# Linear-attention products of a conv-attention-MoE kernel: queries times key-value matrix on two 64-row tiles of TensorE, each head's numerators beside its denominator

## The chip, the cores and the metric

The kernel runs on one NeuronCore of a Trainium2 chip. The metric is the device time of one execution in microseconds (us). Engines by their names in the profile: PE is TensorE's matmul, PEld TensorE's weight load, DVE VectorE, ACT ScalarE, POOL GpSimd, SP SyncE.

## The reference, cut to what matters

The image has 4 batches, 128 channels and 16 x 16 points, so 1024 tokens of 128 channels. Two linear attentions follow one another, and a dense mixture of 8 experts closes the kernel (72 steps of matmuls, over half of the time). In both attentions a key-value matrix is built per head and then multiplied by the queries; one more value, constant 1, gives the denominator:

```python
# first attention: 32 heads of 8 (16 of qkv itself, 16 of the convolved qkv)
v = jnp.pad(v, ((0, 0), (0, 0), (0, 1), (0, 0)), constant_values=1.0)
vk = jnp.einsum('bhdn,bhen->bhde', v, k)
out = jnp.einsum('bhde,bhen->bhdn', vk, q)
out = out[:, :, :-1] / (out[:, :, -1:] + EPS)
...
# second attention: 8 heads of 16
kv = jnp.einsum('bhnd,bhne->bhde', k, v)
k_sum = k.sum(axis=-2)
z = 1.0 / jnp.maximum(jnp.einsum('bhnd,bhd->bhn', q, k_sum), EPS)
out = jnp.einsum('bhnd,bhde,bhn->bhne', q, kv, z)
```

## The kernel before, in words

Every engine has an instruction list written out by hand, in the order in which it runs; semaphores join them. There is no scheduler. Tokens are cut into two halves of 512 (`hf`, four 128-token tiles `t` each, NH = 2, TH = 4), so that one PSUM bank of 512 fp32 columns holds one half.

Stages, with the times of the profiled execution: loads and the q, k, v projection; a 5 x 5 depthwise convolution, of q on DVE (24 operations at L649, `dacc`) and of k and v on PE (800 matmul records on 32 x 32 tiles, L774), up to about 45.6 us; turning of k and v (L852), the first attention and its projection up to about 61 us; first normalization and second attention up to about 80 us; the experts from there to the end.

For the first attention there are four units, `UNITS0`: (set `s` of heads, half `hf`), in the order (0,0), (1,0), (0,1), (1,1). A unit goes through three engines:

- PE: `products` builds the key-value matrix of a batch from `k0T`/`k1T` and `v0T`/`v1T` (129 columns: 128 values and one column of ones), for set 0 in `vk0`, amid the convolution, for set 1 in `vk1`.
- DVE: `mask` (L534) multiplies it by a block-diagonal mask, 128 columns wide (L537), and spreads the ones column over 16 head columns (L538). Result: `vk_m`, 144 columns.
- PE: `attention(n)` (L869) multiplies four tiles of queries by it: four matmuls of 128 rows by 144 columns, two into each of two banks.
- ACT: `denominators` (L407) takes the 16 denominator columns of each tile; DVE: `divide` (L546) takes the reciprocal (L549) and multiplies (L554); PE: `attention_turn` transposes the result (L785); ACT copies it (L413); PE: `project`.

PE's order around it is: `vk1(0)`, `attention(0)`, `attention(1)`, `vk1(1)`, `attention_turn(0)`, `residual0(0)`, `attention_turn(1)`, `project(0,0)`, `attention(2)`, `project(0,1)`, `attention(3)`, `attention_turn(2)`, `residual0(1)`, `project(1,0)`, `attention_turn(3)`, `normed(0)`, `project(1,1)`.

The second attention has two units, the halves: `key_values` (129 columns), `mask_kv` (L602, two operations, L608 and L609), `attend` (L920, four matmuls of 136 columns), `divide1` (L612: maximum L615, reciprocal L617, product L620, which writes `o1` into the space of `v0T`), `attend_turn`. An fp32 matmul of the program is two matmul records and two load records in the trace, a transpose one of each.

Of the kernel before, what the change touches and what calls it, by code (L numbers as in the profile page):

```python
# [35 lines left out]
HEADS1, DIM1, EPS1 = 8, 16, 1e-4  # L36
VW1 = C + HEADS1
# [22 lines left out]
def build(nc, x, w_qkv, dw_kv, pw_kv, dw_q, pw_q, w_proj, a_qkv, a_out, a_b, gate_w, experts, consts, out):  # L60
    ctx = ExitStack()
    with ctx:
        def sb(name, shape, dt=F32):
# [287 lines left out]
        def _(act):  # L351
# [13 lines left out]
            for t in (v0T[:, :, C], v1[:, :, C], v1T[:, :, C]):  # L365
                nc.scalar.activation(t, yc[:, 0, 0:NT], ACT.Copy, bias=1.0).then_inc(s_ones, 1)
# [14 lines left out]
            for m, dst in enumerate((k0T, v0T)):  # L381
                nc.scalar.copy(dst[:, :, 0:C], banks(2 + 2 * m).rearrange("p (t c) -> p t c", c=C)).then_inc(s_kv0_ev, 1)
# [135 lines left out]
        def _(dve):  # L518
# [83 lines left out]
            def mask_kv(hf):  # L602
                dve.wait_ge(s_kvp, hf + 1)
                nb = B // NH
                kvp, dst = pairs(A[hf], 1), kv_m[:, hf * nb:(hf + 1) * nb]
                m16 = mask16.unsqueeze(1).to_broadcast([P, nb, C])
                h16 = heads16.unsqueeze(1).to_broadcast([P, nb, HEADS1])
                nc.vector.tensor_tensor(dst[:, :, 0:C], kvp[:, :, 0:C], m16, ALU.mult).then_inc(s_kvm, 1)  # L608
                nc.vector.tensor_tensor(dst[:, :, C:VW1], kvp[:, :, C:C + 1].to_broadcast([P, nb, HEADS1]), h16,  # L609
                                        ALU.mult).then_inc(s_kvm, 1)  # L610

            def divide1(hf):  # L612
                dve.wait_ge(s_nd1, hf + 1)
                nd = pairs(D[hf])
                nc.vector.tensor_scalar_max(halves(den1, hf), nd[:, :, C:VW1], EPS1).then_inc(s_den1, 1)  # L615
                dve.wait_ge(s_den1, hf + 1)
                nc.vector.reciprocal(halves(rec1, hf), halves(den1, hf)).then_inc(s_rec1, 1)  # L617
                dve.wait_ge(s_rec1, hf + 1)
                rec = halves(rec1, hf).unsqueeze(3).to_broadcast([P, TH, HEADS1, DIM1])
                nc.vector.tensor_tensor(halves(o1, hf).rearrange("p t (h d) -> p t h d", d=DIM1),  # L620
                                        nd[:, :, 0:C].rearrange("p t (h d) -> p t h d", d=DIM1), rec, ALU.mult)\
                    .then_inc(s_o1, 1)
# [33 lines left out]
            for m, dst in enumerate((k1T, v1T)):  # L656
                at = dst[:, :, 0:C].rearrange("p (h t) c -> p t h c", h=NH)[:, 2:4]
                if m == 0:
                    nc.vector.tensor_scalar_max(at, src[:, :, m], 0.0).then_inc(s_ev_d, 1)
                else:  # L660
                    nc.vector.tensor_copy(at, src[:, :, m]).then_inc(s_ev_d, 1)
# [110 lines left out]
        def _(pe):  # L772
            def mm(dst, lhsT, rhs, start=True, stop=True, onto_sum=False):
                return nc.tensor.matmul(dst, lhsT, rhs, start=start, stop=stop, skip_group_check=onto_sum)  # L774
# [94 lines left out]
            def attention(n):  # L869
                s, hf, bank = UNITS0[n]  # L870
                for t in range(hf * TH, (hf + 1) * TH):
                    last = mm(pairs(bank)[:, t % TH, 0:VW0], q_0[:, s, t * P:(t + 1) * P], vk_m[:, s, t // 2, :])
                last.then_inc(s_nd0, 1)

            def attention_turn(n):
                s, hf, bank = UNITS0[n]
                pe.wait_ge(s_a0T, n + 1)
                transposes(bank, att0T[:, s], hf, s_a0t)

            def residual0(hf):  # L880
# [241 lines left out]
```

## Time and profile before

| | |
|---|---|
| median of 3 runs | 192.16 us (192.13 to 192.5) |
| profiled execution | 192.39 us, of which the span of the trace is 190.6 us |
| PE busy | 178.7 us, 94% |
| DVE busy | 150.7 us, 79% |
| ACT busy | 89.5 us, 47% |
| POOL busy | 62.4 us, 33% |
| granted TensorE clock, mean | 0.995 of full speed |

The span is what the hardware profiler recorded of the instructions; 1.79 us of the execution lie around it. Busy time of PE is modelled: a matmul's record is longer than the distance to the next one's start, since matmuls are pipelined. The distance between starts is read from the timeline instead: (length of a group minus length of one record) over (count minus one).

### The profile page before, as it was taken

How to read it: one execution, taken by the hardware profiler on the slowest of the kernel's cores; microseconds unless marked ns; L12 is line 12 of the kernel's file. 1: busy time of each engine (PE TensorE's matmuls, PEld its weight loads, DVE VectorE, ACT ScalarE, POOL GpSimd, SP SyncE). 2: the span in 40 equal slices, each digit the busy share in tenths (PEclk: the TensorE clock that was granted, in tenths of full speed). 3: DMA queues.
4: the chain of work that ended last, by engine and by line, in shares of the span. 5: the costliest groups of instructions: out<-in, count | busy, mean ns of one | idle time of the engine just before them, and what ended most of it. 6: DMA issues, size and time to landing. Idle time of an engine off the chain costs nothing.

```text
span 190.6 us, 3692 instructions
## 1 busy us (share of the span) xinstructions
PE 178.7 (94%) x1551; PEld 135.9 (71%) x1551; DVE 150.7 (79%) x243; ACT 89.5 (47%) x162; POOL 62.4 (33%) x48
## 2 busy tenths in 40 slices
PE   6969899997999998899999999999999999999990
PEld 4435566675999777678687888788888888888860
DVE  0899999998549678667578887967787897887984
ACT  3170090002532528347646676556755756564550
POOL 8000047004702200120021359434255543752222
PEclk9999999999999999999999999999999999999998
DMA  5999000000000000000000332400030200300202
GB/s 175 290 426 394 27 3 3 3 3 3 0 2 0 3 0 0 0 5 0 0 0 0 82 149 82 138 0 2 0 113 0 107 3 0 110 3 13 99 0 110
DMA packets 3557, 11.20 MB, mean 59 GB/s; under 512 B 915, under 2 KB 1749, under 8 KB 3285
## 3 DMA queue, kind: packets, MB, share of 16 engines
q1 hardware_dynamic: 3252, 10.51, 15.7%
q10 hardware_dynamic: 288, 0.46, 0.7%
q8 instruction: 12, 0.20, 0.4%
q14 instruction: 5, 0.03, 0.1%
HBM read 10.41 MB, written 0.56 MB: 58 GB/s over the span
## 4 chain that ended last, share of the span: by engine, by line
PE 61%; DVE 27%; POOL 3%; issue 3%; DMA 2%; ACT 1%; SPq 0%; DVEq 0%; POOLq 0%
PE ps L774 58%; DVE dacc L649 17%; PE ps L785 3%; POOL acc L304 3%; DMA pwkv_sb<-pw_kv_d 2%; DVE yc L735 1%; DVE q L722 1%; PE ps L852 1%; DVE hlo L727 1%; DVE tn L570 1%; DVE cw L523 1%; DVE qpad L531 1%; ACT att0T L473 1%; DVE acc L769 1%; DVE tn L577 1%
## 5 line engine op out<-in xcount | busy, mean ns | idle before, releaser
L722 DVE TENSOR_TENSOR q<-ps,att0T 128x512 f32<-128x512 f32 x48 | 33.1, 689 | 17.5 <-ACT att0T L473 17.1
L473 ACT ACTIVATE att0T<-ps 128x512 f32<-128x512 f32 x48 | 28.8, 600 | 37.2 <-PE ps L774 37.1
L727 DVE TENSOR_TENSOR hlo<-q,hhi 128x512 fp32r<-128x512 f32 x48 | 42.0, 874 | 0.1
L774 PE MATMUL ps<-xhi,whi 128*128 128x512 f32 x96 | 38.2, 398 | 0.2 <-DVE q L722 0.2
L774 PE MATMUL ps<-xhi,wlo 128*128 128x512 f32 x96 | 37.9, 395 | 0.0
L774 PE MATMUL ps<-xlo,whi 128*128 128x512 f32 x96 | 37.7, 393 | 0.0
L289 POOL TENSOR_TENSOR wlo<-exp_sb,whi 128x768 fp32r<-128x768 f32 (+1 forms) x16 | 26.7, 1676 | 25.6 <-DVE dacc L649 13.2
L649 DVE SCALAR_TENSOR_TENSOR dacc<-qpad,dwq_sb,dacc 128x1120 f32<-128x1120 f32 x24 | 34.2, 1426 | 0.8
L304 POOL TENSOR_TENSOR acc<-acc,yc 128x512 f32<-128x512 f32 x15 | 20.4, 1363 | 36.5 <-DVE yc L735 36.5
L774 PE MATMUL ps<-img,cw 32*32 32x512 f32 x800 | 28.6, 608 | 2.3 <-DVE img L641 1.5
L477 ACT CAST hhi<-q 128x512 fp32r<-128x512 f32 x48 | 29.6, 616 | 1.2 <-DVE q L722 1.0
L774 PEld LDWEIGHTS ps<-img,cw 32*32 32x32 f32 x800 | 16.6, 103 | 12.6 <-issue 7.4
L774 PEld LDWEIGHTS ps<-xhi,whi 128*128 128x128 f32 x96 | 18.0, 188 | 4.8 <-POOL wlo L289 0.6
L774 PEld LDWEIGHTS ps<-xlo,whi 128*128 128x128 f32 x96 | 18.0, 188 | 4.1
L774 PEld LDWEIGHTS ps<-xhi,wlo 128*128 128x128 f32 x96 | 18.0, 187 | 4.2
L774 PE MATMUL ps<-hlo,whi 128*128 128x512 f32 x48 | 19.1, 398 | 0.1
L774 PE MATMUL ps<-hhi,whi 128*128 128x512 f32 x48 | 19.1, 398 | 0.0
L774 PE MATMUL ps<-hhi,wlo 128*128 128x512 f32 x48 | 18.9, 393 | 0.0
L295 POOL TENSOR_TENSOR rstd<-vare,mhalf 128x4 f32<-128x4 f32 x4 | 4.4, 1106 | 30.3 <-DVE vare L565 30.3
L735 DVE TENSOR_TENSOR yc<-ps,att 128x512 f32<-128x512 f32 x16 | 10.9, 684 | 1.3 <-POOL acc L304 1.3
L774 PEld LDWEIGHTS ps<-hlo,whi 128*128 128x128 f32 x48 | 9.0, 188 | 2.6 <-DVE hlo L727 0.8
L774 PEld LDWEIGHTS ps<-hhi,whi 128*128 128x128 f32 x48 | 9.0, 188 | 2.4 <-ACT hhi L477 0.2
(135 smaller groups left out, 194.9 us busy)
## 6 DMA issues: line engine op xcount, KB each, us to landing
exp_sb<-experts_d SPq DMA_DIRECT2D x2, 2304.0 KB, 12.1
att<-comb_d SPq DMA_DIRECT2D x8, 512.0 KB, 3.7
out_d<-acc SPq DMA_DIRECT2D x2, 256.0 KB, 2.1
x_sb<-x_d SPq DMA_DIRECT2D x1, 256.0 KB, 3.7
x_sb<-x_d ACTq DMA_DIRECT2D x1, 256.0 KB, 4.1
con<-consts_d SPq DMA_DIRECT2D x1, 236.0 KB, 3.5
wqkv_sb<-w_qkv_d ACTq DMA_DIRECT2D x1, 192.0 KB, 3.9
aqkv_sb<-a_qkv_d SPq DMA_DIRECT2D x1, 192.0 KB
```

The costliest lines, as they stand in the source:

```text
L289: nc.gpsimd.tensor_tensor(wlo[:, e % 2, at], exp_sb[:, e, at], f32(whi[:, e % 2, at]), ALU.subtract).then_inc(s_wlo, 1)
L295: nc.gpsimd.tensor_tensor(rstd[:, at], vare[:, at], mhalf[:, at], ALU.pow).then_inc(s_rstd, 1)
L304: nc.gpsimd.tensor_tensor(acc[:, hf, :], acc[:, hf, :], yc[:, hf, :], ALU.add).then_inc(s_acc, 1)
L473: nc.scalar.activation(sil[:, k % 2, :], ps[:, FIRST[0] + k % 2, :], ACT.Silu).then_inc(s_sil, 1)
L477: nc.scalar.copy(hhi[:, k % RING, :], hid[:, k % RING, :]).then_inc(s_hhi, 1)
L523: nc.vector.tensor_tensor(cw[:, :, taps, :], dwkv_sb[:, :, taps].unsqueeze(3).to_broadcast([P, 2, n, CH]), pwkv_sb[:, :, :].unsqueeze(2).t ...
L649: nc.vector.scalar_tensor_tensor(sums, window, tap, sums, ALU.mult, ALU.add).then_inc(s_dwt, 1)
L722: nc.vector.tensor_tensor(hid[:, k % RING, :], ps[:, FIRST[1] + k % 2, :], sil[:, k % 2, :], ALU.mult)\
L727: nc.vector.tensor_tensor(hlo[:, k % RING, :], hid[:, k % RING, :], f32(hhi[:, k % RING, :]), ALU.subtract).then_inc(s_hlo, 1)
L735: nc.vector.tensor_tensor(yc[:, hf, :], ps[:, Y[e % 2][hf], :], cb[:, e % 2, cols(hf)], ALU.mult)\
L774: return nc.tensor.matmul(dst, lhsT, rhs, start=start, stop=stop, skip_group_check=onto_sum)
L785: last = nc.tensor.transpose(ps[:, bank, (t % TH) * P:(t % TH + 1) * P], src[:, t, :], ident)
```

## The change

The 128 rows (channels) of the contraction are cut into two halves of 64 rows. The key-value matrix is block-diagonal by heads, so the first 64 rows give only the first half of the heads and the last 64 rows the other. Each matmul of queries becomes two, of 64 rows by 72 columns (68 in the second attention), the first into bank `bank`, the second into bank `bank + 1`. The columns are interleaved: each head's 8 (16) values are followed by its own column of ones. So `v0T`, `v1T` and `v1` hold 144 (136) columns instead of 129, the key-value product has as many, and the mask is one operation of full width. DVE's division of a unit is two products, one for each bank, and the evacuation of `v1T` is two copies on ACT and two on DVE. `o1` gets a space of its own.

```diff
-        v0T = sb("v0T", [P, NT, C + 1])
+        v0T = sb("v0T", [P, NT, HEADS0, COL0])
-        o1 = v0T[:, :, 0:C]
+        o1 = sb("o1", [P, NT, C])
...
-            for m, (dst, func) in enumerate(((k1T, ACT.Relu), (v1T, ACT.Copy))):
-                at = dst[:, :, 0:C].rearrange("p (h t) c -> p t h c", h=NH)[:, 0:2]
-                nc.scalar.activation(at, src[:, :, m], func).then_inc(s_ev_a, 1)
+            nc.scalar.activation(k1T[:, :, :].rearrange("p (h t) c -> p t h c", h=NH)[:, 0:2], src[:, :, 0], ACT.Relu)\
+                .then_inc(s_ev_a, 1)
+            for t in range(2):
+                nc.scalar.copy(v1T[:, :, :, 0:DIM0].rearrange("p (h t) a d -> p t h a d", h=NH)[:, t],
+                               src[:, t, 1].rearrange("p h (a d) -> p h a d", d=DIM0)).then_inc(s_ev_a, 1)
...
             def mask(dst, vk, nb, done):
-                m8 = mask8.unsqueeze(1).to_broadcast([P, nb, C])
-                h8 = heads8.unsqueeze(1).to_broadcast([P, nb, HEADS0])
-                nc.vector.tensor_tensor(dst[:, :, 0:C], vk[:, :, 0:C], m8, ALU.mult).then_inc(done, 1)
-                nc.vector.tensor_tensor(dst[:, :, C:VW0], vk[:, :, C:C + 1].to_broadcast([P, nb, HEADS0]), h8,
-                                        ALU.mult).then_inc(done, 1)
+                m8 = mask8.unsqueeze(1).to_broadcast([P, nb, VW0])
+                nc.vector.tensor_tensor(dst, vk[:, :, 0:VW0], m8, ALU.mult).then_inc(done, 1)
...
-                num = pairs(bank)[:, :, 0:C].rearrange("p t (h d) -> p t h d", d=DIM0)
-                rec = halves(rec0[:, s], hf).unsqueeze(3).to_broadcast([P, TH, HEADS0, DIM0])
-                dst = halves(att0T[:, s], hf).rearrange("p t (h d) -> p t h d", d=DIM0)
-                nc.vector.tensor_tensor(dst, num, rec, ALU.mult).then_inc(s_a0T, 1)
+                dst = halves(att0T[:, s], hf).rearrange("p t (r h d) -> p t r h d", r=2, d=DIM0)
+                for r in range(2):
+                    num = by_heads(bank, HEADS0, COL0)[:, r, :, :, 0:DIM0]
+                    rec = rec0[:, s, hf, r].unsqueeze(3).to_broadcast([P, TH, HEADS0 // 2, DIM0])
+                    nc.vector.tensor_tensor(dst[:, :, r], num, rec, ALU.mult).then_inc(s_a0T, 1)
...
                 for t in range(hf * TH, (hf + 1) * TH):
-                    last = mm(pairs(bank)[:, t % TH, 0:VW0], q_0[:, s, t * P:(t + 1) * P], vk_m[:, s, t // 2, :])
+                    for r in range(2):
+                        rows = slice(r * ROWS, (r + 1) * ROWS)
+                        last = mm(ps[:, bank + r, (t % TH) * P:(t % TH) * P + VW0 // 2], q_0[rows, s, t * P:(t + 1) * P],
+                                  vk_m[rows, s, t // 2, r * VW0 // 2:(r + 1) * VW0 // 2])
                 last.then_inc(s_nd0, 1)
```

`mask_kv`, `divide1` and `attend` are changed in the same way, with heads of 16 and 68 columns. The waits follow: for one mark of a mask instead of two, for two of a division instead of one.

How the rows stand on PE, from `vk1(0)` on. Before (`vk_m,q` is `attention`, `v1T,k1T` is `vk1`, `con,att0T` a transpose, `con,x_sb` the residual, `wproj_sb,att` `project`):

```order
L774 MATMUL ps<-v1T,k1T 128x129 x4
L774 MATMUL ps<-vk_m,q 128x144 x8
L774 MATMUL ps<-v1T,k1T 128x129 x4
L785 MATMUL ps<-con,att0T 128x128 x4
L774 MATMUL ps<-con,x_sb 128x128 x4
L785 MATMUL ps<-con,att0T 128x128 x4
L774 MATMUL ps<-wproj_sb,att 128x128 x4
L774 MATMUL ps<-vk_m,q 128x144 x4
L774 MATMUL ps<-wproj_sb,att 128x128 x4
L774 MATMUL ps<-vk_m,q 128x144 x4
```

And after the change:

```order
L779 MATMUL ps<-v1T,k1T 128x144 x4
L779 MATMUL ps<-vk_m,q 128x72 x16
L779 MATMUL ps<-v1T,k1T 128x144 x4
L790 MATMUL ps<-con,att0T 128x128 x4
L779 MATMUL ps<-con,x_sb 128x128 x4
L790 MATMUL ps<-con,att0T 128x128 x4
L779 MATMUL ps<-wproj_sb,att 128x128 x4
L779 MATMUL ps<-vk_m,q 128x72 x8
L779 MATMUL ps<-wproj_sb,att 128x128 x4
L779 MATMUL ps<-vk_m,q 128x72 x8
```

Nothing changes its place; each group of queries' matmuls has twice the count and half the columns, and stands between groups of full-height matmuls as before. The two units at the front are one run of 16, the other two stand alone.

On DVE, from the last copy of `v1T` on, before:

```order
L661 COPY v1T<-ps 128x2x2x128
L537 TENSOR_TENSOR vk_m<-ps,con 128x2x128
L538 TENSOR_TENSOR vk_m<-ps,con 128x2x16
L549 RECIPROCAL rec<-den 128x64
L554 TENSOR_TENSOR att0T<-ps,rec 128x512
L549 RECIPROCAL rec<-den 128x64
L554 TENSOR_TENSOR att0T<-ps,rec 128x512
```

And after:

```order
L665 COPY v1T<-ps 128x2x16x8 x2
L547 TENSOR_TENSOR vk_m<-ps,con 128x288
L557 RECIPROCAL rec<-den 128x64
L563 TENSOR_TENSOR att0T<-ps,rec 128x4x64 x2
L557 RECIPROCAL rec<-den 128x64
L563 TENSOR_TENSOR att0T<-ps,rec 128x4x64 x2
```

The second operation of the mask is gone, and the copy and each division have become two operations of half the size.

## Rows read from the trace of the kernel before

**Rows 1.** The page, part 4: the chain that ended last, by engine.

```profile
PE 61%; DVE 27%; POOL 3%; issue 3%; DMA 2%; ACT 1%; SPq 0%; DVEq 0%; POOLq 0%
```

**Rows 2.** Busy time in stretches: us, length, then PE, PEld, DVE, ACT, POOL; clock.

```profile
50.20:61.00 10.80, 10.80 (x94) 10.67 (x93) 7.01 (x22) 2.65 (x7) 2.19 (x4) 1.00 0.00 1
69.10:80.00 10.90, 9.17 (x66) 7.74 (x66) 8.01 (x27) 5.98 (x10) 1.01 (x1) 1.00 0.00 0
```

**Rows 3.** Timeline 48 to 54 us: start, us, engine, line, what, count, idle before it.

```profile
48.45 0.68 DVE L661 COPY v1T<-ps 128x512 f32<-128x512 f32 x1
49.24 0.99 PEld L774 LDWEIGHTS ps<-v1T,k1T 128*128 128x128 f32 x8
49.37 1.05 PE L774 MATMUL ps<-v1T,k1T 128*128 128x129 f32 x8
50.26 2.13 PE L774 MATMUL ps<-vk_m,q 128*128 128x144 f32 x16
52.29 0.69 DVE L554 TENSOR_TENSOR att0T<-ps,rec 128x512 f32<-128x512 f32 x1
53.03 0.45 PEld L785 LDWEIGHTS ps<-con,att0T 128*128 128x128 f32 x4
```

**Rows 4.** Timeline 57 to 63 us: the fourth unit and the first normalization.

```profile
58.41 0.88 DVE L558 BATCH_NORM_STATS2 bn<-ps 128x6 f32<-128x128 f32 x4
60.34 0.72 PE L774 MATMUL ps<-wproj_sb,att 128*128 128x128 f32 x5
61.01 0.66 PE L785 MATMUL ps<-con,att0T 128*128 128x128 f32 x4
62.39 0.14 PEld L785 LDWEIGHTS ps<-con,tn 128*128 128x128 f32 x1 [0.18 <-DVE tn L570]
```

**Rows 5.** Timeline 65 to 70 us: a matmul of 2 rows, a mask, the first `attend`.

```profile
65.25 1.05 PE L774 MATMUL ps<-aqkv_sb,tnT 128*128 128x128 f32 x8
66.24 0.18 PEld L774 LDWEIGHTS ps<-bias_r,ones_r 2*128 2x128 f32 x1
68.63 0.41 DVE L608 TENSOR_TENSOR kv_m<-ps,con 128x256 f32<-128x256 f32 x1
68.96 0.17 DVE L609 TENSOR_TENSOR kv_m<-ps,con 128x16 f32<-128x16 f32 x1
69.17 0.99 PEld L774 LDWEIGHTS ps<-kv_m,att0T 128*128 128x128 f32 x8 [0.27 <-DVE kv_m L609]
69.18 1.19 PE L774 MATMUL ps<-kv_m,att0T 128*128 128x136 f32 x8
```

**Rows 6.** Timeline 34.2 to 35.7 us: from full height to 32 x 32 tiles.

```profile
34.01 0.72 PE L774 MATMUL ps<-v0T,k0T 128*128 128x129 f32 x5
34.66 0.23 PEld L774 LDWEIGHTS ps<-img,cw 32*32 32x32 f32 x32
```

**Rows 7.** Timeline 76 to 80 us: the second `attend` and what covers it.

```profile
76.61 1.09 PE L774 MATMUL ps<-kv_m,att0T 128*128 128x136 f32 x8
77.05 1.11 DVE L577 TENSOR_SCALAR tn<-dacc,mv,rstd 128x128 f32<-128x128 f32 x4 [0.79 <-POOL rstd L295]
78.08 0.18 DVE L615 TENSOR_SCALAR den<-ps 128x32 f32<-128x32 f32 x1
79.43 0.42 PEld L785 LDWEIGHTS ps<-con,v0T 128*128 128x128 f32 x4 [1.07 <-DVE v0T L620]
```

**Rows 8.** Groups by line and form: busy us, mean ns of one, idle before it.

```profile
L774 PE MATMUL ps<-vk_m,q 128*128 128x144 f32 x32 | 4.4, 286 | 0.0
L774 PE MATMUL ps<-kv_m,att0T 128*128 128x136 f32 x16 | 2.3, 286 | 0.1
L774 PE MATMUL ps<-v1T,k1T 128*128 128x129 f32 x16 | 2.1, 274 | 0.0
```

**Rows 9.** Timeline 44 to 47 us: the end of the convolution on PE and on DVE.

```profile
44.71 1.08 ACT L394 COPY stage<-ps 128x512 f32<-128x512 f32 x2 [16.18 <-PE ps L774]
45.53 1.28 DVE L653 COPY stage<-ps 128x512 f32<-128x512 f32 x2
```

More of the change, by code:

```diff
@@ L23 @@
 HEADS0 = C // DIM0
-VW0 = C + HEADS0
+COL0 = DIM0 + 1
+VW0 = HEADS0 * COL0
 KS = 5
@@ L36 @@
 HEADS1, DIM1, EPS1 = 8, 16, 1e-4
-VW1 = C + HEADS1
+COL1 = DIM1 + 1
+VW1 = HEADS1 * COL1
+ROWS = C // 2
 LN_EPS = 1e-5
@@ L92, in build @@
         k0T = sb("k0T", [P, NT, C])
-        v0T = sb("v0T", [P, NT, C + 1])
+        v0T = sb("v0T", [P, NT, HEADS0, COL0])
         k1T = sb("k1T", [P, NT, C])
-        v1T = sb("v1T", [P, NT, C + 1])
+        v1T = sb("v1T", [P, NT, HEADS0, COL0])
         vk_m = sb("vk_m", [P, 2, B, VW0])
-        den0 = sb("den0", [P, 2, NT, HEADS0])
-        rec0 = sb("rec0", [P, 2, NT, HEADS0])
+        den0 = sb("den0", [P, 2, NH, 2, TH, HEADS0 // 2])
+        rec0 = sb("rec0", [P, 2, NH, 2, TH, HEADS0 // 2])
         att0T = sb("att0T", [P, 2, NT, C])
@@ L107, in build @@
         warm = sb("warm", [P, 1])
-        v1 = sb("v1", [P, NT, C + 1])
+        v1 = sb("v1", [P, NT, HEADS1, COL1])
+        o1 = sb("o1", [P, NT, C])
         kv_m = sb("kv_m", [P, B, VW1])
-        den1 = sb("den1", [P, NT, HEADS1])
-        rec1 = sb("rec1", [P, NT, HEADS1])
+        den1 = sb("den1", [P, NH, 2, TH, HEADS1 // 2])
+        rec1 = sb("rec1", [P, NH, 2, TH, HEADS1 // 2])
         xhi = sb("xhi", [P, TOK], F32R)
@@ L167, in banks, with by_heads @@
             return ps[:, first:first + n, :].rearrange("p a c -> p (a c)")
+        def by_heads(first, heads, width):
+            both = ps[:, first:first + 2, :].rearrange("p r (t c) -> p r t c", c=P)
+            return both[:, :, :, 0:heads // 2 * width].rearrange("p r t (h e) -> p r t h e", e=width)
         def pairs(first, n=2):
@@ L364, in _ @@
             act.wait_ge(s_zero, 1)
-            for t in (v0T[:, :, C], v1[:, :, C], v1T[:, :, C]):
-                nc.scalar.activation(t, yc[:, 0, 0:NT], ACT.Copy, bias=1.0).then_inc(s_ones, 1)
+            for t, heads in ((v0T[:, :, :, DIM0], HEADS0), (v1[:, :, :, DIM1], HEADS1), (v1T[:, :, :, DIM0], HEADS0)):
+                zeros = yc[:, 0, 0:NT * heads].rearrange("p (t h) -> p t h", h=heads)
+                nc.scalar.activation(t, zeros, ACT.Copy, bias=1.0).then_inc(s_ones, 1)
             nc.scalar.activation(ones_r[:, :], yc[0:2, 0, 0:P], ACT.Copy, bias=1.0).then_inc(s_ones, 1)
@@ L380, in _ @@
             act.wait_ge(s_kv0, 1)
-            for m, dst in enumerate((k0T, v0T)):
-                nc.scalar.copy(dst[:, :, 0:C], banks(2 + 2 * m).rearrange("p (t c) -> p t c", c=C)).then_inc(s_kv0_ev, 1)
+            nc.scalar.copy(k0T[:, :, :], banks(2).rearrange("p (t c) -> p t c", c=C)).then_inc(s_kv0_ev, 1)
+            nc.scalar.copy(v0T[:, :, :, 0:DIM0], banks(4).rearrange("p (t h d) -> p t h d", h=HEADS0, d=DIM0))\
+                .then_inc(s_kv0_ev, 1)
             act.wait_ge(s_w1, 64)
@@ L406, in denominators @@
                 act.wait_ge(s_nd0, n + 1)
-                nc.scalar.activation(halves(den0[:, s], hf), pairs(bank)[:, :, C:VW0], ACT.Copy, bias=EPS0)\
+                nc.scalar.activation(den0[:, s, hf], by_heads(bank, HEADS0, COL0)[:, :, :, :, DIM0], ACT.Copy, bias=EPS0)\
                     .then_inc(s_den0, 1)
@@ L605, in mask_kv @@
                 kvp, dst = pairs(A[hf], 1), kv_m[:, hf * nb:(hf + 1) * nb]
[L606 to L610, printed above, removed]
+                m16 = mask16.unsqueeze(1).to_broadcast([P, nb, VW1])
+                nc.vector.tensor_tensor(dst, kvp[:, :, 0:VW1], m16, ALU.mult).then_inc(s_kvm, 1)
             def divide1(hf):
                 dve.wait_ge(s_nd1, hf + 1)
-                nd = pairs(D[hf])
-                nc.vector.tensor_scalar_max(halves(den1, hf), nd[:, :, C:VW1], EPS1).then_inc(s_den1, 1)
+                nd = by_heads(D[hf], HEADS1, COL1)
+                nc.vector.tensor_scalar_max(den1[:, hf], nd[:, :, :, :, DIM1], EPS1).then_inc(s_den1, 1)
                 dve.wait_ge(s_den1, hf + 1)
-                nc.vector.reciprocal(halves(rec1, hf), halves(den1, hf)).then_inc(s_rec1, 1)
+                nc.vector.reciprocal(rec1[:, hf], den1[:, hf]).then_inc(s_rec1, 1)
                 dve.wait_ge(s_rec1, hf + 1)
[L619 to L622, printed above, removed]
+                dst = halves(o1, hf).rearrange("p t (r h d) -> p t r h d", r=2, d=DIM1)
+                for r in range(2):
+                    rec = rec1[:, hf, r].unsqueeze(3).to_broadcast([P, TH, HEADS1 // 2, DIM1])
+                    nc.vector.tensor_tensor(dst[:, :, r], nd[:, r, :, :, 0:DIM1], rec, ALU.mult).then_inc(s_o1, 1)
             def x_low(hf):
@@ L655, in _ @@
             src = banks(TURN_BANK[2]).rearrange("p (t m h c) -> p t m h c", t=2, m=2, h=NH)
[L656 to L661, printed above, removed]
+            nc.vector.tensor_scalar_max(k1T[:, :, :].rearrange("p (h t) c -> p t h c", h=NH)[:, 2:4], src[:, :, 0], 0.0)\
+                .then_inc(s_ev_d, 1)
+            for t in range(2):
+                nc.vector.tensor_copy(v1T[:, :, :, 0:DIM0].rearrange("p (h t) a d -> p t h a d", h=NH)[:, 2 + t],
+                                      src[:, t, 1].rearrange("p h (a d) -> p h a d", d=DIM0)).then_inc(s_ev_d, 1)
             mask_vk1(0)
@@ L809, in products @@
             def products(bank, b, kT, vT):
+                at, width = (b % 2) * 2 * C, vT.shape[2] * vT.shape[3]
                 for n in range(2):
-                    last = mm(ps[:, bank, (b % 2) * 2 * C:(b % 2) * 2 * C + C + 1], kT[:, 2 * b + n, :],
-                              vT[:, 2 * b + n, :], n == 0, n == 1)
+                    last = mm(ps[:, bank, at:at + width], kT[:, 2 * b + n, :],
+                              vT[:, 2 * b + n, :, :].rearrange("p h e -> p (h e)"), n == 0, n == 1)
                 return last
@@ L842, in _ @@
             conv(range(VK0_AT, NTAP)).then_inc(s_conv, 1)
-            pe.wait_ge(s_vkm0, 2)
+            pe.wait_ge(s_vkm0, 1)
             for i in (2, 0, 3, 1):
@@ L871, in attention @@
                 for t in range(hf * TH, (hf + 1) * TH):
-                    last = mm(pairs(bank)[:, t % TH, 0:VW0], q_0[:, s, t * P:(t + 1) * P], vk_m[:, s, t // 2, :])
+                    for r in range(2):
+                        rows = slice(r * ROWS, (r + 1) * ROWS)
+                        last = mm(ps[:, bank + r, (t % TH) * P:(t % TH) * P + VW0 // 2], q_0[rows, s, t * P:(t + 1) * P],
+                                  vk_m[rows, s, t // 2, r * VW0 // 2:(r + 1) * VW0 // 2])
                 last.then_inc(s_nd0, 1)
@@ L920, in attend @@
             def attend(hf):
-                pe.wait_ge(s_kvm, 2 * hf + 2)
+                pe.wait_ge(s_kvm, hf + 1)
                 pe.wait_ge(s_qa, hf + 1)
                 for t in range(hf * TH, (hf + 1) * TH):
-                    last = mm(pairs(D[hf])[:, t % TH, 0:VW1], qa[:, t * P:(t + 1) * P], kv_m[:, t // 2, :])
+                    for r in range(2):
+                        rows = slice(r * ROWS, (r + 1) * ROWS)
+                        last = mm(ps[:, D[hf] + r, (t % TH) * P:(t % TH) * P + VW1 // 2], qa[rows, t * P:(t + 1) * P],
+                                  kv_m[rows, t // 2, r * VW1 // 2:(r + 1) * VW1 // 2])
                 last.then_inc(s_nd1, 1)
             def attend_turn(hf):
-                pe.wait_ge(s_o1, hf + 1)
+                pe.wait_ge(s_o1, 2 * hf + 2)
                 transposes(A[hf], o1, hf, s_o1t)
@@ L955, in _ @@
             mix_q(1)
-            pe.wait_ge(s_ev_a, 2)
-            pe.wait_ge(s_ev_d, 2)
+            pe.wait_ge(s_ev_a, 3)
+            pe.wait_ge(s_ev_d, 3)
             vk1(0)
             attention(0)
-            pe.wait_ge(s_vkm1, 2)
+            pe.wait_ge(s_vkm1, 1)
             pe.wait_ge(s_q1ev, 1)
@@ L970, in _ @@
             project(0, 1)
-            pe.wait_ge(s_vkm1, 4)
+            pe.wait_ge(s_vkm1, 2)
             attention(3)
@@ L1105 @@
     con[:, C_ID:C_ID + P] = np.eye(P)
-    con[:, C_M8:C_M8 + C] = np.kron(np.eye(HEADS0), np.ones((DIM0, DIM0)))
-    con[:, C_H8:C_H8 + HEADS0] = np.kron(np.eye(HEADS0), np.ones((DIM0, 1)))
-    con[:, C_M16:C_M16 + C] = np.kron(np.eye(HEADS1), np.ones((DIM1, DIM1)))
-    con[:, C_H16:C_H16 + HEADS1] = np.kron(np.eye(HEADS1), np.ones((DIM1, 1)))
+    con[:, C_M8:C_M16] = np.kron(np.eye(HEADS0), np.ones((DIM0, COL0)))
+    con[:, C_M16:C_TIE] = np.kron(np.eye(HEADS1), np.ones((DIM1, COL1)))
     con[:, C_TIE:C_TIE + E * E] = -np.tril(np.ones((E, E)), -1).reshape(-1) * float(np.finfo(np.float32).tiny)
```

15 lines of the change are left out of this document (7 added, 8 removed).

## The prediction

> **What bounds the kernel now.** I read the chain that ended last first: 61% of the span is PE, 27% DVE [rows 1]. Then the stretches: between 50.2 and 61 us PE is busy for all of 10.80 us, while DVE is for 7.01 and ACT for 2.65; between 69.1 and 80 us PE has 9.17 of 10.90 [rows 2]. So the first attention is a stretch in which each nanosecond added to PE's stream is time, and the second is a relay between DVE and PE. The change touches these two and, lightly, the convolution. The experts after 80 us are not touched; they start later or earlier by what is gained or lost ahead of them.
>
> The timeline then says where PE has room. `attention_turn(0)` loads at 53.03, just after DVE ends the division at 52.29 + 0.69 = 52.98 [rows 3]: both chains arrive together. At `attention_turn(3)` PE waits a little: the last of five `project` records starts at 60.34 + 0.72 - 0.275 = 60.79 and its columns are through about 0.11 later, 60.90, and the turn begins at 61.01 [rows 4]. Behind it the four transposes of `tn` wait for DVE, the last until 62.39 [rows 4].
>
> **What the matmuls of queries cost now.** The pace (start to start) of a record: 144 columns (2.13 - 0.286) / 15 = 0.123 us [rows 3, 8]; 136 columns (1.09 - 0.279) / 7 = 0.116 [rows 7], where 0.279 is a pipelined record's length (the mean of 0.286 in rows 8 has the one that waited for its load); 129 columns (1.05 - 0.274) / 7 = 0.111 [rows 3, 8]. So columns set it, at about 0.85 ns each, and the next load runs beneath. A unit of the first attention is 8 records, 0.98 us of PE; one of the second 0.93.
>
> **What they cost on two tiles.** A record of 72 columns would stream in 0.06 us. But its weights are still 128 columns wide, and that load is not shorter: where it is exposed, in the first `attend`, eight records last 1.19 instead of 1.09 us [rows 5, 7], 0.10; eight loads of 0.19 in 0.99 have a pace of 0.114 [rows 5], so it is no longer than that. I take 0.11. A load of only 2 rows is recorded with 0.18 us [rows 5], like the full ones: rows don't shorten it. So each tile is bound by its loads, at 0.11 to 0.12 us a record; I take 0.116. Do the two tiles load at the same time? In the convolution 32 loads of 32 x 32 lie within 0.23 us [rows 6]. At 0.85 ns a column one takes 0.027, so one after another they would need 0.87 us. I take the tiles as parallel: 8 records each, 8 x 0.116 = 0.93 us a unit, against 0.98. The halved columns buy nearly nothing.
>
> The second part is the passage between heights. Before the 2-row matmul, the last full one starts at 65.25 + 1.05 - 0.275 = 66.03, its columns are through at 66.14, and the load begins only at 66.24 [rows 5]: 0.10 us in which PE stands, and the load, otherwise hidden, is exposed too. From full height to 32 x 32 it is the same: last start 34.01 + 0.72 - 0.274 = 34.46, through at 34.57, load at 34.66, 0.09 later [rows 6]. So a passage costs 0.10 + 0.11 = 0.21 us, and a run of 64-row matmuls between full ones has two. The Trainium skill, "TensorEngine Tiling (Array Packing)", section Key Properties, says that changing the tiling mode drains TensorE; by that rule, the trace agrees.
>
> - `attention(0)` and `(1)`, one run: 0.21 + 15 x 0.116 + 0.06 + 0.21 = 2.22, against 16 x 0.123 = 1.97: **+0.25**.
> - `attention(2)` and `(3)`: 0.21 + 7 x 0.116 + 0.06 + 0.21 = 1.29, against 0.98: **+0.31** each.
> - `attend(0)`: PE is idle ahead of it (0.27 waiting for the mask [rows 5]), so entering costs nothing new; 7 x 0.116 + 0.06 + 0.21 = 1.08 against 0.93: **+0.15**.
> - `attend(1)`: +0.36 of PE time, see below.
>
> **The rest.** Products: 144 instead of 129 columns, 8 x 0.012 = 0.10 by the paces; by 15 x 0.85 ns it is 0.10 as well, of which the load that bounded 129 takes nothing back: **+0.09** for `vk1(0)` and for `vk1(1)`. `vk0` costs 0.2 in the convolution, covered: ACT takes up the finished convolution at 44.71, DVE ends its taps only at 45.53 [rows 9]. `key_values`: +0.04. Masks: the second operation starts 0.33 after the first and lasts 0.17 [rows 5], together 0.50 to the result; one of 272 columns is 0.41 + 16 x 1.04 ns = 0.43: **-0.07** for each, five times, of which two lie on the path: that among DVE's taps, and that ahead of `attend(0)`. Divisions: two products of half the size are 0.33 + 0.41 = 0.74 (a product of 256 columns, [rows 5]) against 0.69 [rows 3]: **+0.06**. The two copies of `v1T` the same: the load behind it at 49.24 had its matmul at 49.37, 0.02 of room beyond the load's 0.11 [rows 3], so +0.06 - 0.02 = **+0.04**. ACT's larger fills of ones lie in its idle time at the start.
>
> **Sum, first attention.** -0.07 (taps) + 0.04 + 0.09 + 0.25 + 0.09 + 0.31 = +0.71 where `project(0,1)` ends and DVE's statistics (58.41) begin. DVE goes on with division 3 at +0.71 + 0.06 = +0.77 and then normalizes. PE comes to `attention_turn(3)` at +0.71 + 0.31 = +1.02, less the 0.11 of room: +0.91. But behind it PE waited for DVE's `tn`, up to 62.39 [rows 4], and DVE is at +0.77. So it is **+0.77** there, and the last `attention`'s passages are half hidden.
>
> **Second attention.** -0.07 (mask) + 0.15 = +0.08 in PE's stream, which carries through `project1(0)` to DVE's statistics. `attend(1)`: its results came at 76.61 + 1.09 = 77.70, DVE is busy with `tn` to 78.16 and takes them up at 78.08 [rows 7]; now they come 0.21 later plus nothing for the pace, still in time, and the transposes of `tn` wait for DVE as well. Then +0.06 of division before the turn at 79.43. That is **+0.14** at the start of the experts. (If the cover of about 0.4 us were gone, it would be up to 0.3 more.)
>
> Together **+0.91 us**. The profiled execution took 192.39 (span 190.6 and 1.79 around it), so it would be 193.3; the median of the runs shown is 0.23 below that execution, 192.16, and the forecast in its terms is **193.1 us**. Two runs of this kernel can differ by some 0.2% (0.38 us), the bound for "same".
>
> **Bounds.** The passage: five of them count (two of the pair, two of `attention(2)`, one of `attend(0)`). If only the standing of 0.10 or only the exposed load of 0.11 is paid, that gives back 0.5: +0.4. If a 64-row tile stands for twice as long, it is 0.5 more: +1.4. The tiles' pace between 0.110 and 0.123 moves it by -0.2 and +0.3. So this case spans 192.5 to 194.0.
>
> **Rivals.**
>
> *A, the loads of the two tiles follow one another* (slower still). For it: in the convolution concurrent tiles differ in columns as well as in rows, here both tiles want all 128 columns. Against it: 32 starts within 0.13 us mean that more than four are in flight, more than either four column strips or four row strips alone would allow. A single unit is then 0.21 + 15 x 0.11 + 0.06 + 0.21 = 2.13, +1.15; the pair +1.9. To `attention_turn(3)`: -0.07 + 0.04 + 0.18 + 1.9 + 2.3 - 0.11 = +4.2, now PE all through; second attention about +1.0 and +0.6. About **198.0 us**.
>
> *B, the passage costs nothing at 64 rows.* For it: every passage seen is to 32 rows. Then units are -0.04 each, the rest +0.25 or so: +0.1, **192.3 us**, no change. The same comes out if PE's stream isn't what bounds 50 to 61 us.
>
> *C, faster: the two tiles really give half the time.* The Trainium skill, "TensorEngine Tiling (Array Packing)", section Theoretical Speedup, gives up to 2 x for contractions of 64 rows or less. As a mechanism here: each tile paced by its 72 columns (0.06 us), loads beneath, the passage hidden by early loads. It decides as soon as a load takes less than 0.08 us on 64 rows. A unit is 0.49 less. DVE and ACT's relay then bounds: division 0 comes 0.35 earlier, the statistics 0.8 earlier, `tn` 0.75; in the second attention 0.35. **191.0 us**. Against it: the 2-row load that is as long as a full one.
>
> [...]
>
> **How the numbers follow.** Forecast 0.71, A 0.08, B 0.12, C 0.09. Slower by over 0.2%: the forecast and A, 0.79, less what lies under 192.5 at the forecast's low edge: 0.78; same 0.13, B and that edge; faster 0.09, C. The range takes in the forecast's span and B: 192.2 to 194.5.
>
> **What would show it.** Right: PE's records of 64*128 come in pairs at 0.05 to 0.06 us a record on average (two tiles, 0.116 each); 0.10 us stand before and after each run, with an exposed load; L538 and L609 gone; two products of 0.41; `attention_turn(3)` about 0.9 later, the start of the experts 0.9 later, and the experts of the same length. Wrong: 0.11 us per 64-row record (A), no gaps (B), 0.03 us per record (C), or a shift of the experts' start that the attentions' stretches don't account for.

## The result, and the profile after

The changed kernel takes 193.06 us in the median of 21 runs (192.64 to 195.03), the kernel before 192.29 of 21 (191.88 to 193.19): a ratio of 1.0042, 95% interval 1.0028 to 1.0057. It is slower, by 0.5 to 1.1 us. Forecast were 193.1 us and +0.91. Executions more than 1.5% slower than the fastest of their kernel (one of `split_runs`, two of `adjacent`, and one of the kernel before in each of the first two rounds of experiments) are in none of the medians and ratios given here for this kernel and its variants.

The profiled execution of the changed kernel is its longest, 195.03 us with a span of 193.2. It lost 2 us before the convolution, which a second profile shows to be no part of the change (below). So the two kernels are compared between marks that each trace has: DVE's copy of the image (`img`), its first copy of the finished convolution (`stage`), and the first load of the experts (`xhi,whi`). In us, and their differences:

| | `img` | `stage` | first load of the experts | `img` to `stage` | `stage` to experts |
|---|---|---|---|---|---|
| before | 10.77 | 45.53 | 80.03 | 34.76 | 34.50 |
| after | 12.86 | 47.56 | 82.70 | 34.70 | 35.14 |
| difference | | | | -0.06 | +0.64 |

From the experts' first load to the end of the span it is 110.6 and 110.5 us. So the change costs 0.64 in the attentions and gives back 0.06 in the convolution.

The timeline of the changed kernel around the first two units (start, us, engine, line, what, count, idle before it), which answers to [rows 3]:

```profile
51.40 1.19 PE L779 MATMUL ps<-v1T,k1T 128*128 128x144 f32 x8
52.51 1.86 PEld L779 LDWEIGHTS ps<-vk_m,q 64*128 64x128 f32 x32
52.51 2.01 PE L779 MATMUL ps<-vk_m,q 64*128 64x72 f32 x32
54.45 1.03 PEld L779 LDWEIGHTS ps<-v1T,k1T 128*128 128x128 f32 x8
54.45 1.25 PE L779 MATMUL ps<-v1T,k1T 128*128 128x144 f32 x8
```

The 32 records of 64 rows are 16 on each of two tiles. If the tiles go in step, their 16 pairs of loads have a pace of (1.86 - 0.187) / 15 = 0.112 us, with 0.187 for one load (group by form below). Before, 16 records of double height and width had 0.123 [rows 3, 8]. So the halves do run side by side, and it buys 0.011 us a pair. Around the run stand the passages: the last record ahead starts at 51.40 + 1.19 - 0.286 = 52.30, its columns are through about 0.12 later, at 52.42, and the first 64-row load starts at 52.51, 0.09 after that, and stands alone; behind the run the first full-height load and its matmul start together at 54.45, exposed. The run adds up: 0.11 for the first load, 15 x 0.112, 0.06 for the last columns and 0.09 of standing are 1.94 us, from 52.51 to 54.45.

The third unit and what waits for it, which answers to [rows 4]:

```profile
58.29 1.11 PE L779 MATMUL ps<-vk_m,q 64*128 64x72 f32 x16
59.33 0.97 PEld L779 LDWEIGHTS ps<-wproj_sb,att 128*128 128x128 f32 x8
60.30 0.76 DVE L563 TENSOR_TENSOR att0T<-ps,rec 128x256 f32<-128x256 f32 x2
60.97 0.88 DVE L567 BATCH_NORM_STATS2 bn<-ps 128x6 f32<-128x128 f32 x4
63.53 1.36 DVE L579 TENSOR_SCALAR tn<-ps,mv,rstd 128x128 f32<-128x128 f32 x4
63.80 0.60 PE L790 MATMUL ps<-con,att0T 128*128 128x128 f32 x4
64.43 0.59 ACT L424 COPY att<-ps 128x512 f32<-128x512 f32 x1 [1.69 <-PE ps L790]
64.95 0.14 PEld L790 LDWEIGHTS ps<-con,tn 128*128 128x128 f32 x1 [0.18 <-DVE tn L579]
65.07 0.97 PEld L779 LDWEIGHTS ps<-wproj_sb,att 128*128 128x128 f32 x8
```

The last load of `tn` still waits for DVE. But `project(1,1)`, whose first load is at 65.07, also needs ACT's copy of `att`, the transposed result of the fourth unit, and that ends only at 64.43 + 0.59 = 65.02: the two chains now arrive together. DVE's statistics start at 60.97 - 47.56 = 13.41 after the mark, before it was 58.41 - 45.53 = 12.88 [rows 4]: +0.53. They start as the division's two products end (60.30 + 0.76 = 61.06; the statistics start a little before it): behind DVE's own work, not behind `project(0,1)`.

The second attention, which answers to [rows 5, 7]:

```profile
71.19 0.43 DVE L616 TENSOR_TENSOR kv_m<-ps,con 128x272 f32<-128x272 f32 x1
71.68 1.11 PE L779 MATMUL ps<-kv_m,att0T 64*128 64x68 f32 x16
79.32 1.11 PE L779 MATMUL ps<-kv_m,att0T 64*128 64x68 f32 x16
80.70 0.18 DVE L621 TENSOR_SCALAR den<-ps 128x32 f32<-128x32 f32 x1
82.11 0.42 PEld L790 LDWEIGHTS ps<-con,o 128*128 128x128 f32 x4 [1.14 <-DVE o L628]
82.70 0.19 PEld L779 LDWEIGHTS ps<-xhi,whi 128*128 128x128 f32 x1 [0.18 <-DVE xlo L632]
```

The one mask of 272 columns is 0.43 where two operations took 0.50. And the groups by form (busy us, mean ns of one, idle before), against [rows 8]:

```profile
L779 PE MATMUL ps<-vk_m,q 64*128 64x72 f32 x64 | 4.2, 277 | 0.0
L779 PEld LDWEIGHTS ps<-vk_m,q 64*128 64x128 f32 x64 | 3.8, 187 | 0.4
L563 DVE TENSOR_TENSOR att0T<-ps,rec 128x256 f32<-128x256 f32 x8 | 3.0, 419 | 0.1
L547 DVE TENSOR_TENSOR vk_m<-ps,con 128x576 f32<-128x576 f32 x1 | 0.7, 748 | 0.0
```

A load of 64 rows is recorded with 187 ns, one of 128 rows with 190. The matmul's record fell only from 286 to 277 ns with half the columns.

### The profile page after: what moved, and what is told of

Same layout as the page of the kernel before. It is cut to its first block, busy times and chain, and to the rows that moved or that the text cites. A ratio compares the mean times of both kernels' runs of the same rounds, so it can differ in the third digit from the quotient of the medians.

```text
span 193.2 us, 3791 instructions
## 1 busy us (share of the span) xinstructions
PE 182.4 (94%) x1599; PEld 137.2 (71%) x1599; DVE 150.8 (78%) x245; ACT 89.8 (46%) x163; POOL 62.6 (32%) x48
## 4 chain that ended last, share of the span: by engine, by line
PE 67%; DVE 23%; POOL 3%; issue 3%; DMA 2%; ACT 1%; DVEq 0%; POOLq 0%
PE ps L779 63%; DVE dacc L655 16%; PE ps L790 3%; POOL acc L311 3%; DMA wqkv_sb<-w_qkv_d 2%; DVE yc L740 1%; DVE q L727 1%; PE ps L858 1%; DVE hlo L732 1%; ACT att0T L484 1%; DVE acc L774 1%; DVE tn L586 1%; POOL rstd L302 1%; DVE bn L567 0%; DVE o L628 0%
## 5 line engine op out<-in xcount | busy, mean ns | idle before, releaser
L655 DVE SCALAR_TENSOR_TENSOR dacc<-qpad,dwq_sb,dacc 128x1120 f32<-128x1120 f32 x24 | 34.2, 1426 | 0.8
L740 DVE TENSOR_TENSOR yc<-ps,att 128x512 f32<-128x512 f32 x16 | 10.9, 684 | 1.3 <-POOL acc L311 1.3
```

The source lines that it names most:

```text
L655: nc.vector.scalar_tensor_tensor(sums, window, tap, sums, ALU.mult, ALU.add).then_inc(s_dwt, 1)
L740: nc.vector.tensor_tensor(yc[:, hf, :], ps[:, Y[e % 2][hf], :], cb[:, e % 2, cols(hf)], ALU.mult)\
```

## The experiments

Theory (T): the matmuls of queries are bound by their loads on either height, so halving the columns buys next to nothing, and each passage between heights costs some 0.2 us. Rivals: the loss comes from DVE's split divisions and the wider products (R1); the passage is free (R2); PE's stream alone bounds the first attention (R3). All times below "to the experts" are from `stage` to the first load of the experts; 34.50 before, 35.14 after.

**full_height: only the tiles undone.**

```diff
 for t in range(hf * TH, (hf + 1) * TH):
-    for r in range(2):
-        rows = slice(r * ROWS, (r + 1) * ROWS)
-        last = mm(ps[:, bank + r, (t % TH) * P:(t % TH) * P + VW0 // 2], q_0[rows, s, t * P:(t + 1) * P],
-                  vk_m[rows, s, t // 2, r * VW0 // 2:(r + 1) * VW0 // 2])
+    last = mm(pairs(bank)[:, t % TH, 0:VW0], q_0[:, s, t * P:(t + 1) * P], vk_m[:, s, t // 2, :])
```

> The changed kernel with the matmuls of queries put back to full height: 128 rows by 144 (136) columns, one per tile of queries. Columns stay interleaved, the mask is one operation, the division stays two products. Theory (two passages between heights per run, the halved columns hidden under loads that are not shorter): the passages and their exposed loads go, the longer key-value products and the split divisions stay. From the copy of the finished convolution on DVE to the first load of the experts it was 34.50 us before and 35.14 after the change; now about 34.79. Time about 0.35 under the changed kernel, 0.2 over the kernel before, 192.5. Rival (the loss is that of DVE's split divisions, copies and of the wider products): no change against the changed kernel, 35.1 and 193.0.

192.4 us in the median, 1.0006 of the kernel before (0.9991 to 1.0021), and 34.78 to the experts. So 0.36 of the 0.64 us is the tiles', by one profile of each.

**interleave_only: the division is one product again as well.**

```diff
-for r in range(2):
-    num = by_heads(bank, HEADS0, COL0)[:, r, :, :, 0:DIM0]
-    rec = rec0[:, s, hf, r].unsqueeze(3).to_broadcast([P, TH, HEADS0 // 2, DIM0])
-    nc.vector.tensor_tensor(dst[:, :, r], num, rec, ALU.mult).then_inc(s_a0T, 1)
+num = pairs(bank)[:, :, 0:VW0].rearrange("p t (h e) -> p t h e", e=COL0)[:, :, :, 0:DIM0]
+rec = rec0[:, s, hf].unsqueeze(3).to_broadcast([P, TH, HEADS0, DIM0])
+nc.vector.tensor_tensor(dst, num, rec, ALU.mult).then_inc(s_a0T, 1)
```

> As full_height, and each division is one product again. Theory: 0.06 less for each of the two divisions on the path, so 34.67 between the two marks and 192.4, no measurable difference from the kernel before. Rival (the loss is DVE's): this one alone falls from 35.1 to the 34.5 of before.

34.65 to the experts: the split divisions cost 0.13, and the tiles with them 0.49. The times don't resolve this: 192.74, ratio 1.0021 (0.9998 to 1.0045). R1 expected 35.1 for `full_height` and the whole fall, to 34.5, only here. By the marks its part is 0.28 of 0.64: 0.13 for the split divisions, and the 0.15 that are left for the wider products and the two copies of `v1T`, less what the single mask gives back. So R1 is out as the whole cause, but it is almost half of it.

**two_loads: both halves of the columns over all 128 rows.**

```diff
-rows = slice(r * ROWS, (r + 1) * ROWS)
+rows = slice(0, P)
```

> The changed kernel with both halves of the columns multiplied over all 128 rows (the masked rows are zero): eight matmuls of 128 rows by 72 columns a unit, no tiles, no passages, twice the loads in one array. Theory (a record can't be faster than its 128-column load of 0.11 us): the pace is 0.112 us a record at 72 columns too, a unit is 16 x 0.112 = 1.79 us, and the time is about 196.5. Rival (columns set the pace, 0.06 us at 72): a unit is 0.98 as before, the time as full_height, 192.5.

196.65 us in the median of 4 runs, ratio 1.0203 (1.0157 to 1.0249), and 38.89 to the experts. Its timeline:

```profile
49.94 3.69 PE L779 MATMUL ps<-vk_m,q 128*128 128x72 f32 x32
53.46 1.19 PE L779 MATMUL ps<-v1T,k1T 128*128 128x144 f32 x8
```

With 0.27 for one record the pace is (3.69 - 0.27) / 31 = 0.110 us at 72 columns, where 144 columns had 0.123: the load sets it. It also shows what the two tiles do: the same 32 records take 2.01 us side by side and 3.69 in one array.

**split_runs: two more passages in each unit of the first attention.**

```diff
 for t in range(hf * TH, (hf + 1) * TH):
+    if t % TH == 2:
+        mm(ps[:, bank, VW0 // 2:VW0 // 2 + 8], x_sb[:, 0:P], ident[:, 0:8])
     for r in range(2):
```

> The changed kernel with one small full-height fp32 matmul (8 columns, into columns of the bank that nobody reads) between the second and third tile of each unit of the first attention: two more passages in each. Theory: each costs 0.09 standing and an exposed load twice, and the small matmul's own second load 0.11, about 0.47 us a unit; the pair and the third unit's results count, +1.4, with the fourth a little more: 1.5 over the changed kernel, 194.6. Rival (a passage costs nothing, the loss is elsewhere): only two loads of 0.11 a unit, +0.6, 193.6.

194.64 us in the median of 3 runs (the fourth took 197.78), ratio 1.0102 (1.005 to 1.0154), and 37.03 to the experts, 1.89 over the changed kernel instead of 1.5. The timeline of PE:

```profile
50.15 0.67 PE L779 MATMUL ps<-vk_m,q 64*128 64x72 f32 x8
50.75 0.39 PE L779 MATMUL ps<-con,x_sb 128*128 128x8 f32 x2
51.07 1.11 PE L779 MATMUL ps<-vk_m,q 64*128 64x72 f32 x16
...
60.99 0.66 PE L790 MATMUL ps<-con,att0T 128*128 128x128 f32 x4
61.48 1.06 PE L779 MATMUL ps<-con,x_sb 128*128 128x128 f32 x8
62.37 1.10 PE L779 MATMUL ps<-wproj_sb,att 128*128 128x128 f32 x8
63.31 0.60 PE L790 MATMUL ps<-con,att0T 128*128 128x128 f32 x4
63.75 0.61 PE L790 MATMUL ps<-con,tn 128*128 128x128 f32 x4
64.59 1.16 PE L779 MATMUL ps<-wproj_sb,att 128*128 128x128 f32 x8 [0.23 <-ACT att L424]
```

The price is as expected: the first product of division 0 starts 0.47 later than in the changed kernel (7.43 instead of 6.96 after `stage`), for one insertion, and the statistics 1.41 later, for three. R2, at 0.2 an insertion, is out. What I had wrong is the fourth: I took it as partly hidden by the waits for `tn`. The four transposes of `tn` now last 0.61 us, the length of four that wait for nothing. Behind them PE waits 0.23 us for ACT's copy of `att`. So the fourth unit has a way of its own to the experts, from its transposes over that copy to `project(1,1)`, which the waits for `tn` do not cover, and 4 x 0.47 = 1.88 is what the experts' start shows.

**adjacent: units 3 and 4 as one run.**

```diff
 attention(2)
-project(0, 1)
 pe.wait_ge(s_vkm1, 2)
 attention(3)
+project(0, 1)
```

> The changed kernel with attention(3) moved ahead of project(0,1), so that units 3 and 4 are one run of 64-row matmuls and two passages (0.40 us of PE) are saved. Theory: it doesn't help, since project(0,1) now comes 0.9 later and DVE's statistics of the first half wait for it, where they had about 0.5 of room: 0.4 to 0.5 slower, 35.6 to the experts, 193.5. Rival (PE's stream alone bounds this stretch): 0.4 faster, 34.75 and 192.65.

193.51 us in the median of 10 runs, ratio 1.0064 (1.005 to 1.0077), and 35.62 to the experts: 0.48 slower than the changed kernel, though two passages are gone. Two more runs took 435 us (granted clock 0.42) and 447 us (1.00); why is open. Its timeline:

```profile
55.80 2.01 PE L779 MATMUL ps<-vk_m,q 64*128 64x72 f32 x32
57.74 1.16 PE L779 MATMUL ps<-wproj_sb,att 128*128 128x128 f32 x8
58.94 0.89 DVE L567 BATCH_NORM_STATS2 bn<-ps 128x6 f32<-128x128 f32 x4 [0.38 <-PE ps L779]
61.61 0.42 PEld L790 LDWEIGHTS ps<-con,att0T 128*128 128x128 f32 x4 [0.63 <-DVE att0T L563]
```

DVE now waits 0.38 us for PE ahead of the statistics, and PE then 0.63 for DVE. R3 is out: the stretch in which PE is busy throughout is not bound by PE's stream alone, but by the relay of a few results between PE and DVE.

**two_masks: each mask in two operations again** (and PE waits for two marks instead of one).

```diff
-nc.vector.tensor_tensor(dst, vk[:, :, 0:VW0], m8, ALU.mult).then_inc(done, 1)
+for at in (slice(0, C), slice(C, VW0)):
+    nc.vector.tensor_tensor(dst[:, :, at], vk[:, :, at], m8[:, :, at], ALU.mult).then_inc(done, 1)
```

> The changed kernel with each mask in two operations again, 128 columns and the rest. Theory: the second operation costs 0.07 where DVE is on the path, twice: amid the taps (34.77 instead of 34.70 from the image's copy to the copy of the finished convolution) and ahead of the first attend (35.21 instead of 35.14 to the experts). Time 193.2. Rival (the single mask buys nothing, the time of one is that of its columns): 34.70 and 35.14.

193.14 us, ratio 1.0037 (1.0015 to 1.0059). From `img` to `stage` 34.76, to the experts 35.21, 0.06 and 0.07 more than the changed kernel: the single mask is worth 0.13 us in all, by the marks.

**hybrid and hybrid_again: what paid, alone.** `interleave_only`, but set 1 keeps its 129 columns, one copy each on ACT and DVE, and two mask operations.

```diff
-v1T = sb("v1T", [P, NT, HEADS0, COL0])
+v1T = sb("v1T", [P, NT, 1, C + 1])
...
-mask(vk_m[:, 1, hf * nb:(hf + 1) * nb], pairs(VK_BANK[hf], 1), nb, s_vkm1)
+nc.vector.tensor_tensor(dst[:, :, :, 0:DIM0], vk[:, :, 0:C].rearrange("p b (h d) -> p b h d", d=DIM0),
+                        m8[:, :, :, 0:DIM0], ALU.mult).then_inc(s_vkm1, 1)
+nc.vector.tensor_tensor(dst[:, :, :, DIM0], vk[:, :, C:C + 1].to_broadcast([P, nb, HEADS0]),
+                        m8[:, :, :, DIM0], ALU.mult).then_inc(s_vkm1, 1)
```

> A version that keeps only what paid: full height, one division, one mask operation for set 0 and for the second attention; set 1 keeps its 129 columns, its single copies and its two mask operations. Theory: against interleave_only 0.09 less for each vk1 and 0.06 less for the copies: 34.43 to the experts (34.50 before), 34.70 from the image's copy on (34.76 before). So 0.14 under the kernel before, 192.1, too little to be told apart by times. Rival (interleaving costs DVE or ACT something in itself): 34.6 or more.

192.13 us, ratio 0.9994 (0.9963 to 1.0025); but 34.77 to the experts instead of 34.43. Its timeline, against [rows 9]:

```profile
45.82 1.07 ACT L403 COPY stage<-ps 128x512 f32<-128x512 f32 x2 [16.36 <-PE ps L781]
45.89 1.28 DVE L662 COPY stage<-ps 128x512 f32<-128x512 f32 x2
```

In this execution ACT could take up the end of PE's convolution only 0.07 ahead of DVE's mark; before it was 0.82. PE transposes ACT's copies first, so it started late. The first load of the queries' matmuls is at 50.84, 4.95 after `stage`; before it was 50.15, 4.62 after it. From there on it is 34.77 - 4.95 = 29.82 us to the experts, where the kernel before has 34.50 - 4.62 = 29.88. Hence the second run:

> The hybrid once more, without an edit. In its profiled execution the way to the experts was 34.77 us instead of 34.43, and all of the 0.33 lay ahead of the first matmul of queries: there PE ended its convolution only 0.06 ahead of DVE's taps instead of 0.6 to 1.1, and the turns began late. Theory: PE's convolution varies from execution to execution by up to a microsecond, whatever the kernel; with an ordinary one it is 34.43. Rival (the hybrid's own edits delay the turns or set 1): 34.77 again, with the first matmul of queries at 4.95 after the copy.

34.43 to the experts and 34.70 from `img` to `stage`, as expected; 191.97 us, ratio 0.998 (0.9959 to 1.0001). By the marks it beats the kernel before by 0.13 us; by the times it can't be told from it. Its timeline:

```profile
44.30 1.07 ACT L403 COPY stage<-ps 128x512 f32<-128x512 f32 x2 [16.40 <-PE ps L781]
45.12 1.28 DVE L662 COPY stage<-ps 128x512 f32<-128x512 f32 x2
```

**after_again: the changed kernel once more, unedited.**

> The changed kernel once more, without an edit. Its profiled execution took 195.03 us with the copy of the image on DVE at 12.86 us instead of 10.77, while its median is 193.06. If that late start belongs to the execution and not to the change, the copy stands at 10.4 to 10.8 here, the way from the copy of the finished convolution to the first load of the experts is 35.14 again, and the time is 193.0 to 193.1. If it belongs to the change (larger fills of ones on ACT, another layout), the copy is at 12.9 again.

193.07 us, ratio 1.0043 (1.0023 to 1.0064); the copy of the image at 10.64, 35.14 to the experts. The late start belonged to the execution.

## Why the prediction came out as it did

The time and the sign were forecast, and the main mechanism holds: the loads set the pace and the passages cost. Three steps, each on which wait ends last, do not. The sum was 0.91 and the marks show 0.58 (0.64 less 0.06). The times say 0.5 to 1.1, so the forecast lies in their interval and the marks' figure at its lower edge. That 193.1 and 193.06 agree to the tenth is therefore in part luck: the sum was too large, and the kernel before came out at 192.29 and not at the 192.16 from which the forecast started. Why the medians differ by 0.2 more than the marks stays open. The wider `vk0` shortens the lead of PE's convolution over DVE's taps, and the hybrid's first profile shows that with a lead of 0.07 some 0.33 is lost, while the changed kernel's two profiles, with 0.89 and 0.58, have the same 35.14. That short leads are more frequent in the changed kernel was only argued.

By the steps of the prediction:

- **The load isn't shorter and sets the pace**: right. I took 0.116 us a record; it is 0.112 (0.110 in `two_loads`).
- **The tiles load at the same time**: right, so rival A is out.
- **A passage costs 0.21**: right within the reading; it is 0.09 of standing and 0.11 for the load, and the insertion that adds two passages and a small load cost 0.47 as worked out ahead. The Trainium skill, "TensorEngine Tiling (Array Packing)", section Key Properties, says that changing the tiling mode drains TensorE; the trace agrees, with the 0.09. Rival B is out. Rival C is out too: the columns are halved, but the pace was the load's. The up to 2 x that the Trainium skill, "TensorEngine Tiling (Array Packing)", section Theoretical Speedup, gives for 64 rows does not appear here, where a pair took 0.112 us instead of 0.123.
- **"+0.71 where `project(0,1)` ends and DVE's statistics (58.41) begin"**: this step failed. In the kernel before the statistics stood behind DVE's own division (57.80 to 58.49), not behind `project(0,1)`, as DVE's timeline of the kernel before has it:

```profile
57.80 0.69 DVE L554 TENSOR_TENSOR att0T<-ps,rec 128x512 f32<-128x512 f32 x1
```

  So of the third unit's +0.31 only the delay of its results counts, without the 0.21 of the passage behind them, but division 2's +0.06 is added. From `stage` on I had +0.78 for the statistics; so it would be 0.04 + 0.09 + 0.25 + 0.09 + 0.10 + 0.06 = +0.63, and it was +0.53. The last 0.1 is the pace, 22 records at 0.112 instead of 0.116. `adjacent` shows how much room there was: half of the 0.9 by which it delays `project(0,1)` was absorbed.
- **Divisions +0.06 each, two on the path**: 0.13 together (`full_height` against `interleave_only`), but one of the two is another than I had. Division 3 costs nothing. `tn` waits for POOL's `rstd`, which hangs on the statistics, and starts 0.04 after it in both kernels (60.98 after 59.92 + 1.02, 63.53 after 62.47 + 1.02), +0.52 from `stage` on where I had +0.84:

```profile
59.92 1.02 POOL L295 TENSOR_TENSOR rstd<-vare,mhalf 128x4 f32<-128x4 f32 x1 [8.55 <-DVE vare L565]
60.98 1.36 DVE L570 TENSOR_SCALAR tn<-ps,mv,rstd 128x128 f32<-128x128 f32 x4
```

```profile
62.47 1.02 POOL L302 TENSOR_TENSOR rstd<-vare,mhalf 128x4 f32<-128x4 f32 x1 [9.08 <-DVE vare L574]
```

  The two that count are division 2, ahead of the statistics, and the last one of the second attention.
- **Masks -0.07, twice**: 0.06 and 0.07 (`two_masks`).
- **The second attention +0.14**: +0.11, the 0.64 at the experts less the 0.53 by which the last load of `tn` is later (64.95 - 47.56 against 62.39 - 45.53). The second `attend` is covered as worked out: the denominators' operation starts at 80.70, while `tn` ends.
- **The fourth unit's passages are half hidden**: in the changed kernel they are, as the last load of `tn` is 0.53 later and the transposes of `attention_turn(3)` are 0.76 later (63.80 - 47.56 against 61.01 - 45.53; I had +0.98). The cover is not the waits for `tn` alone, though. The copy of `att` behind those transposes is a second chain to `project(1,1)`, which I left out, and it now ends with the first. No room is left: one more passage pair was paid in full.

## What to carry to other kernels

Before cutting a matmul into row tiles, compare its streaming time with its weight load. Where a record of 128 weight columns already moves at 0.123 us and its load alone needs 0.11, smaller tiles with the same 128 columns have next to nothing to gain, while each change of height stops the stream and exposes a load, 0.2 us. Group such matmuls, or leave them at full height. And a stretch in which an engine is busy throughout is not yet bound by it: saving 0.4 us of PE by another order made this kernel 0.48 slower. For each wait, look also at what stands ahead on the waiting engine's own list: that would have shown that the statistics followed DVE's division.

## What the runs showed of the hardware that was not expected

The first projection took 8.21 us instead of 5.42 in the profiled execution of the changed kernel, though the granted clock is 1.00 in that stretch. The same 12 records, in the changed kernel and in the kernel before:

```profile
4.62 8.21 PE L779 MATMUL ps<-x_sb,wqkv_sb 128*128 128x512 f32 x12 [0.50 <-DMA wqkv_sb<-w_qkv_d]
```

```profile
4.69 5.42 PE L774 MATMUL ps<-x_sb,wqkv_sb 128*128 128x512 f32 x12 [0.58 <-DMA wqkv_sb<-w_qkv_d]
```

The copy of the image came 2.09 us later with it (12.86 against 10.77): the 2 us by which this execution was longer. Its records start 0.85 us apart up to about 10 us, in the kernel before 0.43. The other profiles have 5.42 to 6.89 us for the same 12 records. What set it is open.

The first 256 records of the convolution, the same in all kernels here, took between 9.7 and 10.9 us up to the first transpose (10.56 to 11.69 us after `img`, less the 0.83 to its start), so PE's lead over DVE at the end of the convolution is anything from 0.07 to 1.16 us. Nearly all of this spread is one gap: ahead of the last 52 of these records PE stands for 0.21 us (`full_height`) to 1.25 us (`hybrid`), and not at all in `split_runs`, and the profile names nothing that it waits for. What it is stays open. In a kernel whose stage bound is that close, one profile is not enough.
